# Normalising the projected embeddings bank by bank instead of 32 samples at a time

**Profiler page.** One profiled execution on the slowest core, in us unless ns is written; L12 is line 12 of the kernel. 1 busy time (PEld: TensorE's weight loads), 2 busy tenths in 40 slices (PEclk: granted clock), 3 DMA queues, 4 the chain that ended last, 5 costly groups with the idle time before them and its releaser, 6 DMA issues.

```text
span 582.4 us, 18192 instructions
## 1 busy us (share of the span) xinstructions
PE 517.6 (89%) x7515; PEld 400.3 (69%) x7515; DVE 358.8 (62%) x583; ACT 300.2 (52%) x704; POOL 402.3 (69%) x420
## 2 busy tenths in 40 slices
PE   1687998999897999998879999988997979989987
PEld 0564576687776777766658777766776768767776
DVE  6657658776664666656545676757665664756610
ACT  1346644656455564555334656555465554556542
POOL 5777777777777777777777777777777777775000
PEclk9999969999999999999898999999999998999999
DMA  8521241323222141413122131413222231413020
GB/s 224 171 64 27 65 97 24 82 42 87 37 76 52 27 99 28 97 27 98 27 70 57 30 96 29 98 27 89 38 71 55 64 61 28 96 30 87 6 71 1
DMA packets 51750, 37.23 MB, mean 64 GB/s; under 512 B 32530, under 2 KB 41554, under 8 KB 51410
## 3 DMA queue, kind: packets, MB, share of 16 engines
q1 hardware_dynamic: 38066, 22.38, 13.9%
q0 software_dynamic: 13312, 13.66, 12.1%
q10 hardware_dynamic: 288, 0.01, 0.0%
HBM read 27.09 MB, written 8.92 MB: 62 GB/s over the span
## 4 chain that ended last, share of the span: by engine, by line
POOL 66%; issue 21%; PE 8%; DVE 2%; ACT 1%; DMA 1%; POOLq 0%; ACTq 0%; DVEq 0%
POOL rows L447 66%; PE head_ps L565 2%; DMA rows<-in_table,idx_all 1%; PE u_ps L499 1%; PE head_ps L599 1%; PE head_ps L654 1%; DMA base_sb<-in_base_c 0%; PE z_ps L527 0%; PE head_ps L621 0%; ACT head_mem L828 0%; PE head_ps L540 0%; PE head_ps L543 0%; PE head_ps L539 0%; PE head_ps L606 0%; PE y_ps L516 0%
## 5 line engine op out<-in xcount | busy, mean ns | idle before, releaser
L447 POOL DMA_INDIRECT rows<-in_table,idx_all x416 | 402.1, 967 | 131.5 <-issue 126.2
L933 DVE TENSOR_REDUCE y_sum<-y_sq 128x32 f32<-128x1024 f32 x64 | 78.0, 1219 | 83.1 <-ACT y_sq L750 81.9
L499 PE MATMUL u_ps<-pat,rows_n 128*64 128x192 f32 (+4 forms) x1024 | 85.0, 311 | 5.8 <-DVE rows_n L926 5.7
L499 PEld LDWEIGHTS u_ps<-pat,rows_n 128*64 128x64 f32 x1024 | 71.5, 142 | 18.0 <-issue 9.8
L733 ACT ACTIVATE row_std<-row_var,eps_sb 128x8 f32<-128x8 f32 (+1 forms) x64 | 19.2, 300 | 120.2 <-DVE row_var L917 114.3
L940 DVE TENSOR_TENSOR items<-y_ps,y_inv 128x1024 f32<-128x1024 f32 x64 | 78.4, 1224 | 2.2
L467 PEld LDWEIGHTS front_ps<-eye_sb,rows 128*128 128x128 f32 x208 | 22.5, 145 | 82.9 <-DMA rows<-in_table,idx_all 60.9
L750 ACT ACTIVATE y_sq<-y_ps 128x1024 f32<-128x1024 f32 x64 | 65.6, 1025 | 16.9 <-PE y_ps L516 15.9
L467 PE MATMUL front_ps<-eye_sb,rows 128*128 128x128 f32 x208 | 38.3, 299 | 33.0 <-DMA rows<-in_table,idx_all 32.9
L516 PE MATMUL y_ps<-u_sb,ws_g 64*128 64x512 f32 x256 | 66.6, 595 | 0.0
L527 PEld LDWEIGHTS z_ps<-items 128*32 128x32 f32 x4096 | 48.6, 110 | 21.3 <-issue 12.3
(11 more groups left out here) (122 smaller groups left out, 677.4 us busy)
## 6 DMA issues: line engine op xcount, KB each, us to landing
spill<-pair_mem SPq DMA_DIRECT2D x16, 544.0 KB
rows<-in_table,idx_all POOLq DMA_INDIRECT x416, 2.5
dense_mem<-in_dense SPq DMA_DIRECT2D x4, 512.0 KB, 5.1
dense_sb<-in_dense SPq DMA_DIRECT2D x32, 64.0 KB
head_mem<-in_wl SPq DMA_DIRECT2D x1, 1280.0 KB
w_sb<-in_w SPq DMA_DIRECT2D x1, 1280.0 KB, 6.6
packed<-spill SPq DMA_DIRECT2D x32, 30.0 KB
packed<-spill SPq DMA_DIRECT2D x16, 54.0 KB
```

The lines of the kernel that those rows point to most:

```text
L447: pool.indirect_dma_start(rows[h][:, t, :], None, table, bass.IndirectOffsetOnAxis(ap=idx_all[:, at:at + 1], axis=0)).then_inc(gathered[h] ...
L499: ins = nc.tensor.matmul(u_ps[64 * x:64 * x + 64, (lo - b0) * PROJ:(hi - b0) * PROJ], rows_n[:, ch * CHUNK_TILES + t, :], pat[:, t, lo - t ...
L933: V.tensor_reduce(out=y_sum[:], in_=y_sq[:], axis=AX, op=ALU.add).then_inc(y_summed, 1)
```

**Old kernel.**

| | before |
|---|---|
| median of 3 runs | 586.7 us (582.47 to 587.01) |
| profiled execution, time | 584.21 us |
| profiled execution, span | 582.4 us |
| mean granted TensorE clock | 0.977 |
| TensorE busy | 517.6 us (89%) |
| GpSimd busy | 402.3 us (69%) |
| VectorE busy | 358.8 us (62%) |
| ScalarE busy | 300.2 us (52%) |

**Computes.**

```python
e = stack([tbl_f[ids[:, f]] for f in range(26)], axis=1)   # 2048 x 26 x 64
x = layer_norm(dense_t @ Wd.T, gd, bd)                     # 2048 x 128
y = layer_norm(einsum('bnd,ed->bne', e, Ws), gs, bs)
y = einsum('bne,pn->bep', y, Wsi)                          # 26 -> 32 projections
y = layer_norm(y, gsi, bsi)                                # the norm that is changed
T = concatenate([x[:, None, :], swapaxes(y, 1, 2)], axis=1)  # 33 items of 128
Z = einsum('bnd,bmd->bnm', T, T)                           # pairwise products
out = layer_norm(Z[:, TRIL_I, TRIL_J] @ Wl.T, gl, bl)      # then mask to 384
h = maximum(concatenate([out, dense_t], 1) @ W_top1 + b_top1, 0)
h = maximum(h @ W_top2 + b_top2, 0)
return h @ W_top3
```

**Patch.** Square, sum, root, reciprocal and items of y are each split into two instructions, one for each PSUM bank of 16 samples. The products that write y_ps still signal once for both banks, and the z products wait until both halves of the items are written. On ScalarE the root of the first bank stands ahead of the copy of u for the next unit, the root of the second bank behind it. On VectorE both sums stand ahead of the first reciprocal.

```diff
--- before.py
+++ after.py
@@ -289,6 +289,10 @@
         def at_end(i):
             return isinstance(i, int) and i == PASSES - 1
 
+        def bank(x):
+
+            return slice(x * BANK_B, (x + 1) * BANK_B)
+
         def at_start(i):
             return isinstance(i, int) and i == 0
 
@@ -507,7 +511,7 @@
             def y_mm(u, par):
 
                 pe.wait_ge(u_copied, u + 1)
-                wait(pe, items_done, u)
+                wait(pe, items_done, 2 * u)
                 both = [slice(64 * x, 64 * x + 64) for x in range(UNIT // BANK_B)]
                 for x, part in enumerate(both):
                     nc.tensor.matmul(y_ps[:, x, :], ws_b[part, :], wss_rows[part].rearrange("p b q -> p (b q)"),
@@ -518,7 +522,7 @@
 
             def z_mm(u, par):
 
-                pe.wait_ge(items_done, u + 1)
+                pe.wait_ge(items_done, 2 * u + 2)
                 pe.wait_ge(x_put, u + 1)
                 wait(pe, pairs_done, u)
                 for g in range(GSLOTS):
@@ -744,16 +748,16 @@
                 nc.scalar.activation(items[par][:, :, 0].rearrange("p (j g) -> p j g", j=4), src,
                                      ACT.Copy).then_inc(x_put, 1)
 
-            def y_square(u):
+            def y_square(u, x):
                 act.wait_ge(y_done, u + 1)
-                wait(act, y_summed, u)
-                nc.scalar.activation(y_sq[:].rearrange("p b q -> p (b q)"),
-                                     y_ps[:].rearrange("p a n -> p (a n)"), ACT.Square).then_inc(y_squared, 1)
-
-            def y_std_f(u):
-                act.wait_ge(y_summed, u + 1)
-                wait(act, y_invd, u)
-                nc.scalar.activation(y_std[:], y_sum[:], ACT.Sqrt, bias=eps_sb[:],
+                wait(act, y_summed, 2 * u + (x - 1))
+                nc.scalar.activation(y_sq[:, bank(x), :].rearrange("p b q -> p (b q)"), y_ps[:, x, :],
+                                     ACT.Square).then_inc(y_squared, 1)
+
+            def y_std_f(u, x):
+                act.wait_ge(y_summed, 2 * u + (x + 1))
+                wait(act, y_invd, 2 * u + (x - 1))
+                nc.scalar.activation(y_std[:, bank(x)], y_sum[:, bank(x)], ACT.Sqrt, bias=eps_sb[:],
                                      scale=1.0 / PROJ).then_inc(y_stdd, 1)
 
             def z_copy(u, o, s):
@@ -847,12 +851,14 @@
                     if not (at_start(i) and s == 0):
                         z_copy(u - 1, (s - 1) // BLK_SLOTS % 2, (s - 1) % BLK_SLOTS)
                     put_x(u, s % 2, i, s // 4, s % 4)
-                    y_square(u)
+                    y_square(u, 0)
+                    y_square(u, 1)
                     if not (at_end(i) and s >= 6):
                         turn_copy(u + 2, (s + 2) % 4)
+                    y_std_f(u, 0)
                     if not (at_end(i) and s == SLOTS - 1):
                         u_copy_f(u + 1, 1 - s % 2)
-                    y_std_f(u)
+                    y_std_f(u, 1)
                     head_slots(i, head_late, s)
                     if prepares(i):
                         prepare_slot(u)
@@ -927,18 +933,19 @@
                                 row_inv[:, 0:n].unsqueeze(2).to_broadcast([P, n, D_SPARSE]),
                                 ALU.mult).then_inc(rows_scaled, 1)
 
-            def y_reduce(u):
-                dve.wait_ge(y_squared, u + 1)
-                wait(dve, y_stdd, u)
-                V.tensor_reduce(out=y_sum[:], in_=y_sq[:], axis=AX, op=ALU.add).then_inc(y_summed, 1)
-
-            def normalise(u, par):
-                dve.wait_ge(y_stdd, u + 1)
-                V.reciprocal(y_inv[:], y_std[:]).then_inc(y_invd, 1)
-                dve.wait_ge(y_invd, u + 1)
+            def y_reduce(u, x):
+                dve.wait_ge(y_squared, 2 * u + (x + 1))
+                wait(dve, y_stdd, 2 * u + (x - 1))
+                V.tensor_reduce(out=y_sum[:, bank(x)], in_=y_sq[:, bank(x), :], axis=AX, op=ALU.add).then_inc(y_summed, 1)
+
+            def normalise(u, par, x):
+                dve.wait_ge(y_stdd, 2 * u + (x + 1))
+                V.reciprocal(y_inv[:, bank(x)], y_std[:, bank(x)]).then_inc(y_invd, 1)
+                dve.wait_ge(y_invd, 2 * u + (x + 1))
                 wait(dve, z_done, u - 1)
-                V.tensor_tensor(items[par][:, :, 1:1 + PROJ], y_ps[:].rearrange("p a (b q) -> p (a b) q", q=PROJ),
-                                y_inv[:].unsqueeze(2).to_broadcast([P, UNIT, PROJ]), ALU.mult).then_inc(items_done, 1)
+                V.tensor_tensor(items[par][:, bank(x), 1:1 + PROJ], y_ps[:, x, :].rearrange("p (b q) -> p b q", q=PROJ),
+                                y_inv[:, bank(x)].unsqueeze(2).to_broadcast([P, BANK_B, PROJ]),
+                                ALU.mult).then_inc(items_done, 1)
 
             def packed_low_f(i, o, part):
                 steps = pack_parts[part]
@@ -1027,8 +1034,10 @@
                     head_slots(i, head_early, s)
                     if prepares(i) and u - 1 in x_slots:
                         x_norm(x_slots[u - 1])
-                    y_reduce(u)
-                    normalise(u, s % 2)
+                    y_reduce(u, 0)
+                    y_reduce(u, 1)
+                    normalise(u, s % 2, 0)
+                    normalise(u, s % 2, 1)
                     if not (at_end(i) and s >= 6):
                         gram_reduce(u + 2, (s + 2) // 4 % 2, (s + 2) % 4)
                     head_slots(i, head_late, s)
```

**Estimate beforehand.** GpSimd's 416 gathers were taken to bound the kernel at 528 us, with 46.6 us after the last. Savings of 0.4 us in the tail and perhaps 0.3 us before it, summed as 0.4 to 0.8 of 587, gave 586 us (581.5 to 588.5).

**After the run.** Run time went up by 0.72%.

Over 20 runs of each, the kernel went from 584.05 to 588.46 us: 1.0072 times as long, with a 95% interval of 1.0058 to 1.0087. The mean granted TensorE clock of the two executions was 0.954 and 0.977, but the clock does not account for the difference: over the 20 runs of the changed kernel it lay between 0.954 and 0.980, and the runs at the lower values were not the slower ones (586.56 us at 0.959, 589.13 us at 0.980).

The account below looks back on a forecast made before the run.

Parts of the forecast that it names:

- a sum of 0.4 to 0.8 us to the good: Whole kernel: 0.4 us saved in the last unit's y chain plus perhaps 0.3 us in units before it, about 0.1%.
- The step that failed: All units but the last few: GpSimd's gathers wait for no engine, so a shorter y chain only lengthens TensorE's wait for rows.
- The strongest way to a slower time: Gathers beside doubled small VectorE instructions: 0.02 us more on each of 416, adding 8 us, 595 us; over 1% slower: 0.03.
- The sum of the tail: After the last gather: the last unit's y chain falls from 4.3 to 3.9 us, saving 0.4 us, both roots hidden.
- the 0.3 that the units before the last were to give: Units before the last: perhaps another 0.3 us saved where VectorE holds back the last u products.
- The extra instructions and the later copy of u fall into idle time: Added split instructions and the copy of u delayed by the change: claimed to cost no time.

**Why the prediction was wrong.**

It forecast 586 us and no change, by a sum of 0.4 to 0.8 us to the good. The kernel became 0.72% slower, 584.05 to 588.46 us. That this lies just inside the forecast range of 581.5 to 588.5 us is luck: the range was drawn for the spread of single runs, and the time moved the other way, by a cause that its sum did not have.

**The main cause:** the shorter y chain moved VectorE's products with two SBUF operands into the starts of GpSimd's gathers: the rows product (it scales a group's rows) and packed_l (the subtraction that leaves the low part of the packed pairs). A gather that begins while such a product runs loses its rest, less about 0.13 us. Gathers over 0.97 us rose from 29 to 39, the time that gathers lose from 9.4 to 14.4 us, and as the row of 416 gathers ends only some 49 us before the kernel does, those 5.0 us went straight into the end. In the traces packed_l made 2.1 us of the rise, the rows product 1.8 and three products of the preparation 1.3. Two measurements show the cause. With the same instructions but the first bank's root back behind the copy of u, rows product and packed_l cost the gathers 2.7 us instead of 8.2, and the kernel took 583.27 us. With these two products cut to one column in both kernels, the changed one and the one before differed by 0.5 us instead of 4.4. How much of the preparation's 1.3 us belongs to the change is not shown: it varies from trace to trace.

**The step that failed:** the prediction said that the gathers wait for no other engine, and so that in all units but the last few a shorter y chain only lets TensorE wait longer for rows. It read that from GpSimd's idle time, 131.5 us with 126.2 of it the gap between gathers. But a gather that is held up by a VectorE product shows as busy, not as idle: one that began 0.18 us behind a rows product's start took 1.33 us with no wait in front of it beyond the usual 0.30. The trace of the kernel before held the sign: the mean gather took 967 ns and the median 944, so 402.1 less 416 x 0.944 us, or 9.4 us, were being lost within the busy time, and I took the mean as the cost of a gather.

**The strongest way to a slower time** named the right place, gathers that run longer, but with a wrong cause and form: 0.02 us more on each beside the doubled small instructions, 595 us in all. The usual gather stayed at 944 ns; ten more of them were long, most by 0.1 to 0.5 us. The 320 added instructions, all in place with the root moved back, brought no time over the kernel before (583.27 us against 584.49).

**The sum of the tail** held in size, with its parts shared out otherwise. The last unit's y chain fell from 4.33 to 3.73 us, 0.6 where 0.4 was estimated for it. From the last gather to the end the kernel before took 49.3 us (49.2 with the products cut), and three traced kernels with y by banks (the root moved back, a sum added in each unit, the two products cut) took 48.5 to 48.6, so 0.6 to 0.8 us less. That leaves at most 0.2 us for the 0.3 that the units before the last were to give; and 0.4 and 0.3 make 0.7, not the 0.8 of the sum's upper end. The profiled execution of the change itself took 50.0, with a wait for one dense load. With the tail of those three kernels the result is, by terms, +5.0 us in the gathers and -0.7 in the tail, +4.3, against 4.4 measured.

**"The extra instructions and the later copy of u fall into idle time"** held for these instructions themselves. What it overlooked is that the time that they free is time at which something else then runs: the rows product came 0.4 to 0.5 us sooner behind the turn of its rows in two of four groups, and 0.15 us in the 8-row group, where the product had stood just behind a gather's start and now stood just ahead of one.

**What to carry to other kernels.**

When one engine in a steady rhythm sets the end, compare the mean of its instructions with their median: a difference can be time lost in waits that no idle column shows, and the timeline of the long ones tells what they began inside. A change off the critical path still moves the work that contends with the critical engine, so ask where that work will stand in the rhythm, not only whether the path gets shorter. If the gain is wanted without the loss, it is the order and not the split that has to be chosen: here the same split with the first bank's root behind the copy of u was 0.2% faster than before (583.27 us against 584.49, ratio 0.9966 to 0.9995).

**What the runs showed of the hardware.**

A gather of 944 ns is exposed only at its start: a product with two SBUF operands that began 0.01 us after it left it at 0.95 us, one that began 0.18 us ahead cost it 0.38 us, and the loss was the rest of the product less about 0.13 us. For a product that runs alone the turn lies between 0.042 us ahead, where a gather lost nothing, and 0.048 us, where one lost 0.51. It works the other way too, but weakly: the product that began 0.01 us behind a gather's start took 0.71 us instead of 0.69, and one that began 0.035 us ahead took 0.76 and left the gather as it was.

Steady places in the rhythm were a surprise. As TensorE waits for a gather in over half of the units (36 of 64 before, 33 after), the chain behind it is tied to the gathers' 1.25 us, and the same product meets the same spot in block after block: the 8-row group's rows product fell within 0.2 us of one spot in 10 of 12 blocks before. So a shift of 0.15 us, small beside a rows product of 0.69, did not average out: after it, the product stood 0.06 to 0.18 us ahead of a gather in 6 of these 12 blocks and cost it 0.38 us or more each time.
